# Token weights of the sort moved from VectorE to GpSimd, with VectorE's reciprocals set between its comparisons

### Which function is being tuned?

```python
def reference(x, Wq, ..., macro_w, micro_w, gate_w, up_w, down_w):
    x = x + 0.5 * ffn(layernorm(x)); x = x + attn(layernorm(x)); return x + 0.5 * ffn(layernorm(x))

def ffn(x):                      # 8192 tokens of 128, 4 groups of 2 experts
    macro_scores = sigmoid(xf @ macro_w)
    mv, mi = topk_normalized(macro_scores, 1)       # vals / (sum + 1e-9)
    macro_full = sum(one_hot(mi, 4) * mv[..., None], axis=1)
    micro_scores = sigmoid(einsum('td,gde->tge', xf, micro_w))
    uv, ui = topk_normalized(micro_scores, 2)
    micro_full = sum(one_hot(ui, 2) * uv[..., None], axis=2)
    w = (macro_full[:, :, None] * micro_full).reshape(T, 8)
    h = silu(einsum('td,edf->tef', xf, gate_w)) * einsum('td,edf->tef', xf, up_w)
    return einsum('te,tef,efd->td', w, h, down_w)
```

### Which lines change?

GpSimd gets a new function, `weights`, called ahead of each expert layer. It multiplies the expert scores by the one-hot group, adds them up, and does all of the weights' arithmetic but the exponentials (ScalarE, now in two pieces) and the two reciprocals. These stay on VectorE, which does them after the second and the sixth of its 16 comparison steps, waiting for GpSimd ahead of each. GpSimd now releases the rows to the store. On VectorE, the scans of the positions follow the one-hot directly, and in two places two small dependent chains are interleaved (`mark` counts a result without waiting for it). GpSimd's clearing of the gather buffer, in its `ffn`, now comes after `weights`.

```diff
--- before.py
+++ after.py
@@ -113,6 +113,7 @@
         sig = sb("sig", [P, 3, NT])
         r_a = sb("r_a", [P, NT])
         r_b = sb("r_b", [P, NT])
+        shift = sb("shift", [P, NT])
         cnt_i = sb("cnt_i", [P, GROUPS], I32)
         padded = sb("padded", [P, GROUPS])
         base = sb("base", [P, GROUPS])
@@ -204,6 +205,10 @@
         rt_step = sem("route_step")
         rt_exp_in = sem("route_exp_in")
         rt_exp = sem("route_exp")
+        rt_sums = sem("route_sums")
+        rt_shares = sem("route_shares")
+        rt_norms = sem("route_norms")
+        rt_scales = sem("route_scales")
         rt_onehot = sem("route_onehot")
         rt_rank = sem("route_rank")
         rt_pos = sem("route_pos")
@@ -563,6 +568,31 @@
                     if i == 2:
                         fill_sources(2 * i + 2)
 
+            def weights(r):
+                micro = logits[:, :, GROUPS:NLOG].rearrange("p t (g e) -> p t e g", e=EXPERTS)
+                oh_t = onehot[:, :, :].rearrange("p g t -> p t g")
+                pool.wait_ge(rt_onehot, r + 1)
+                for e in range(EXPERTS):
+                    step(g.tensor_tensor(r_prod[:, :, e, :], micro[:, :, e, :], oh_t, ALU.mult))
+                step(g.tensor_tensor(r_prod[:, :, :, 0:2], r_prod[:, :, :, 0:2], r_prod[:, :, :, 2:4], ALU.add))
+                g.tensor_tensor(sig[:, 1:3, :].rearrange("p e t -> p t e"), r_prod[:, :, :, 0], r_prod[:, :, :, 1],
+                                ALU.add).then_inc(rt_exp_in, 1)
+                pool.wait_ge(rt_exp, r + 1)
+                g.tensor_scalar(sig[:, :, :], sig[:, :, :], 1.0, None, ALU.add).then_inc(rt_sums, 1)
+                pool.wait_ge(rt_shares, r + 1)
+                step(g.tensor_tensor(r_b[:, :], sig[:, 1, :], sig[:, 2, :], ALU.add))
+                step(g.tensor_scalar(r_b[:, :], r_b[:, :], TOP_EPS, None, ALU.add))
+                step(g.tensor_scalar(r_a[:, :], sig[:, 0, :], TOP_EPS, None, ALU.add))
+                g.tensor_tensor(r_a[:, :], r_a[:, :], r_b[:, :], ALU.mult).then_inc(rt_norms, 1)
+                step(g.tensor_scalar(sig[:, 0, :], sig[:, 0, :], 0.5, None, ALU.mult))
+                step(g.tensor_scalar(shift[:, :], rows[:, :, MEAN], -1.0, None, ALU.mult))
+                step(g.tensor_tensor(rows[:, :, MEAN], shift[:, :], rows[:, :, RSTD], ALU.mult))
+                pool.wait_ge(rt_scales, r + 1)
+                step(g.tensor_tensor(r_a[:, :], sig[:, 0, :], r_a[:, :], ALU.mult))
+                for e in range(EXPERTS):
+                    step(g.tensor_tensor(rows[:, :, W0 + e], sig[:, 1 + e, :], r_a[:, :], ALU.mult))
+                pool.sem_inc(rt_rows, 1)
+
             def ffn(r):
 
                 def fetch(s):
@@ -658,8 +688,10 @@
                 attention_loop(pool, iteration)
 
             router()
+            weights(0)
             ffn(0)
             attention()
+            weights(1)
             ffn(1)
 
 
@@ -701,8 +733,10 @@
                 body(NT // 8, 0)
 
             def sort(r):
+                act.wait_ge(rt_onehot, r + 1)
+                s_.activation(sig[:, 0, :], r_max[:, :], ACT.Exp, scale=-1.0)
                 act.wait_ge(rt_exp_in, r + 1)
-                s_.activation(sig[:, :, :], sig[:, :, :], ACT.Exp, scale=-1.0).then_inc(rt_exp, 1)
+                s_.activation(sig[:, 1:3, :], sig[:, 1:3, :], ACT.Exp, scale=-1.0).then_inc(rt_exp, 1)
 
                 def numbers(i, w):
 
@@ -998,10 +1032,14 @@
                 ins.then_inc(rt_step, 1)
                 dve.wait_ge(rt_step, route_count[0])
 
+            def mark(ins):
+                route_count[0] += 1
+                ins.then_inc(rt_step, 1)
+                return route_count[0]
+
             def sort(r):
                 dve.wait_ge(const_done, 1)
                 macro = logits[:, :, 0:GROUPS]
-                micro = logits[:, :, GROUPS:NLOG].rearrange("p t (g e) -> p t e g", e=EXPERTS)
                 oh_t = onehot[:, :, :].rearrange("p g t -> p t g")
 
                 step(v_.tensor_reduce(r_max[:, :], macro, AX_X, ALU.max))
@@ -1013,37 +1051,21 @@
                                       ALU.is_equal))
                 v_.tensor_copy(onehotb[:, :], onehot[:, :, :].rearrange("p g t -> p (g t)")).then_inc(rt_onehot, 1)
 
-                step(v_.tensor_tensor(r_prod[:, :, :, :], micro,
-                                      oh_t.unsqueeze(2).to_broadcast([P, NT, EXPERTS, GROUPS]), ALU.mult))
-                step(v_.tensor_reduce(sig[:, 1:3, :].rearrange("p e t -> p t e"), r_prod[:, :, :, :], AX_X, ALU.add))
-                v_.tensor_copy(sig[:, 0, :], r_max[:, :]).then_inc(rt_exp_in, 1)
-                dve.wait_ge(rt_exp, r + 1)
-                step(v_.tensor_scalar(sig[:, :, :], sig[:, :, :], 1.0, None, ALU.add))
-                step(v_.reciprocal(sig[:, :, :], sig[:, :, :]))
-
-                step(v_.tensor_tensor(r_b[:, :], sig[:, 1, :], sig[:, 2, :], ALU.add))
-                step(v_.tensor_scalar(r_b[:, :], r_b[:, :], TOP_EPS, None, ALU.add))
-                step(v_.scalar_tensor_tensor(r_a[:, :], sig[:, 0, :], TOP_EPS, r_b[:, :], ALU.add, ALU.mult))
-                step(v_.reciprocal(r_a[:, :], r_a[:, :]))
-                step(v_.scalar_tensor_tensor(r_a[:, :], sig[:, 0, :], 0.5, r_a[:, :], ALU.mult, ALU.mult))
-                for e in range(EXPERTS):
-                    step(v_.tensor_tensor(rows[:, :, W0 + e], sig[:, 1 + e, :], r_a[:, :], ALU.mult))
-                step(v_.scalar_tensor_tensor(rows[:, :, MEAN], rows[:, :, MEAN], -1.0, rows[:, :, RSTD], ALU.mult,
-                                             ALU.mult))
-                dve.sem_inc(rt_rows, 1)
-
                 dve.wait_ge(rt_rank, r + 1)
                 total = TOTAL[:, 0:GROUPS * NT].rearrange("p (g t) -> p g t", g=GROUPS)
                 rank = RANK[:, 0:GROUPS * NT].rearrange("p (g t) -> p g t", g=GROUPS)
                 for k in range(GROUPS):
                     ins = v_.tensor_tensor_scan(cum[:, k, :], ones64[:, :], total[:, k, :], 0.0, ALU.mult, ALU.add)
                 step(ins)
-                step(v_.tensor_tensor(place[:, :, :], cum[:, :, :], total, ALU.subtract))
-                step(v_.tensor_tensor(place[:, :, :], place[:, :, :], rank, ALU.add))
-
-                step(v_.tensor_scalar(cnt_i[:, :], cum[:, :, NT - 1:NT].rearrange("p g t -> p (g t)"), float(PAIR - 1), None,
-                                      ALU.add))
-                step(v_.tensor_scalar(cnt_i[:, :], cnt_i[:, :], 8, 8, ALU.logical_shift_right, ALU.logical_shift_left))
+                count_1 = mark(v_.tensor_scalar(cnt_i[:, :], cum[:, :, NT - 1:NT].rearrange("p g t -> p (g t)"),
+                                                float(PAIR - 1), None, ALU.add))
+                place_1 = mark(v_.tensor_tensor(place[:, :, :], cum[:, :, :], total, ALU.subtract))
+                dve.wait_ge(rt_step, count_1)
+                count_2 = mark(v_.tensor_scalar(cnt_i[:, :], cnt_i[:, :], 8, 8, ALU.logical_shift_right,
+                                                ALU.logical_shift_left))
+                dve.wait_ge(rt_step, place_1)
+                place_2 = mark(v_.tensor_tensor(place[:, :, :], place[:, :, :], rank, ALU.add))
+                dve.wait_ge(rt_step, count_2)
                 step(v_.tensor_copy(padded[:, :], cnt_i[:, :]))
                 step(v_.tensor_tensor_scan(base[:, :], ones64[:, 0:GROUPS], padded[:, :], 0.0, ALU.mult, ALU.add))
                 step(v_.tensor_tensor(base[:, :], base[:, :], padded[:, :], ALU.subtract))
@@ -1053,11 +1075,20 @@
                 step(v_.tensor_reduce(posf[:, :], place[:, :, :].rearrange("p g t -> p t g"), AX_X, ALU.add))
                 step(v_.tensor_copy(pos[:, :], posf[:, :]))
                 halves = pos_i[:, :, :].rearrange("p c u -> p (c u)")
-                step(v_.tensor_scalar(halves[:, 0:NT], pos[:, :], 7, None, ALU.logical_shift_right))
-                step(v_.tensor_copy(pos_slot[:, :], halves[:, 0:NT]))
-                step(v_.tensor_scalar(halves[:, 0:NT], pos[:, :], P - 1, None, ALU.bitwise_and))
-                step(v_.tensor_copy(pos_in[:, :], halves[:, 0:NT]))
-
+                slots = mark(v_.tensor_scalar(halves[:, 0:NT], pos[:, :], 7, None, ALU.logical_shift_right))
+                places = mark(v_.tensor_scalar(halves[:, NT:2 * NT], pos[:, :], P - 1, None, ALU.bitwise_and))
+                dve.wait_ge(rt_step, slots)
+                mark(v_.tensor_copy(pos_slot[:, :], halves[:, 0:NT]))
+                dve.wait_ge(rt_step, places)
+                step(v_.tensor_copy(pos_in[:, :], halves[:, NT:2 * NT]))
+
+                def invert_sums():
+                    dve.wait_ge(rt_sums, r + 1)
+                    v_.reciprocal(sig[:, :, :], sig[:, :, :]).then_inc(rt_shares, 1)
+
+                def invert_norms():
+                    dve.wait_ge(rt_norms, r + 1)
+                    v_.reciprocal(r_a[:, :], r_a[:, :]).then_inc(rt_scales, 1)
 
                 def hot(i, w):
                     step_ = HOTS * i + w
```

(8 more changed lines are left out.)

### Where does the old version spend its time?

How to read it: one execution, slowest core, us unless ns; L and a number is a source line. 1 busy time by engine, 2 the same in 40 slices (tenths; PEclk the granted TensorE clock), 3 DMA queues, 4 the chain that set the end, 5 groups by cost and what they waited for, 6 DMA issues and landing times.

```text
span 1063.7 us, 25741 instructions
## 1 busy us (share of the span) xinstructions
PE 872.5 (82%) x8192; PEld 700.1 (66%) x8192; DVE 773.2 (73%) x3662; ACT 660.7 (62%) x1430; POOL 588.3 (55%) x723
## 2 busy tenths in 40 slices
PE   7735999999447898888888888888887269999995
PEld 7724999999414565566555555555564149999895
DVE  5594877777557888887888888788884856666563
ACT  5535767777214676766776677667656167777672
POOL 4104777777333565665555566555433037777774
PEclk9999999999857999999999999999999559999998
DMA  9075111111474333444333334434310441111110
GB/s 288 3 163 111 46 48 52 47 49 46 104 203 112 102 96 88 110 115 112 106 99 98 99 102 121 107 106 112 94 41 1 96 94 45 48 48 50 47 45 23
DMA packets 80044, 92.39 MB, mean 87 GB/s; under 512 B 9668, under 2 KB 70796, under 8 KB 74920
## 3 DMA queue, kind: packets, MB, share of 16 engines
q1 hardware_dynamic: 70952, 73.62, 26.6%
q0 software_dynamic: 8960, 17.14, 6.0%
HBM read 59.15 MB, written 30.48 MB: 84 GB/s over the span
## 4 chain that ended last, share of the span: by engine, by line
PE 36%; DVE 23%; DMA 12%; issue 11%; ACT 10%; POOL 7%; SPq 1%; POOLq 0%; ACTq 0%; DVEq 0%
DVE bank L1183 10%; PE bank L1406 6%; ACT prob L858 4%; POOL prob L573 4%; DMA q_stack<-negmaxT 4%; DMA prob<-token_rows,ids 3%; PE bank L1443 3%; PE bank L1374 3%; PE bank L1375 3%; PE bank L1376 3%; PE bank L1505 3%; DVE maxs L1183 3%; DMA x<-norm_space,ids 2%; PE bank L1321 2%; PE bank L1489 2%
## 5 line engine op out<-in xcount | busy, mean ns | idle before, releaser
L1183 DVE CUSTOM_DVE_ANT_0 bank<-bank,mask_qk 128x256 f32<-128x256 f32 (+1 forms) x1024 | 330.9, 388 | 84.5 <-PE bank L1468 79.2
L624 POOL TENSOR_SCALAR_AFFINE_SELECT prob<-prob 128x512 f32<-128x512 f32 x256 | 158.5, 634 | 203.1 <-ACT prob L858 202.7
L858 ACT ACTIVATE prob<-bank 128x512 f32<-128x512 f32 x384 | 219.4, 606 | 44.3 <-PE bank L1484 29.0
L573 POOL DMA_INDIRECT prob<-token_rows,ids x140 | 145.0, 1036 | 113.6 <-DVE ids L1094 71.3
L1139 DVE TENSOR_TENSOR ffn_space<-ffn_space,bank 128x512 f32<-128x512 f32 x140 | 96.0, 686 | 80.9 <-ACT ffn_space L748 56.0
L1406 PE MATMUL bank<-down_s,ffn_space 128*128 x1120 | 151.1, 278 | 4.5 <-DVE ffn_space L1139 4.3
L1406 PEld LDWEIGHTS bank<-down_s,ffn_space 128*128 128x128 f32 x1120 | 137.7, 192 | 9.0 <-issue 8.5
L1183 DVE DVE_READ_ACCUMULATOR2_ANT maxs<- 128x1 f32 x1024 | 142.1, 139 | 0.0
L1484 PE MATMUL bank<-q_stack,k_stack 98*128 98x256 bf16 x512 | 99.7, 277 | 13.8 <-DMA q_stack<-negmaxT 13.4
L726 ACT ACTIVATE pv_s<-prob 128x128 f32<-128x128 f32 x140 | 66.7, 491 | 65.3 <-DMA prob<-token_rows,ids 65.2
L1468 PE MATMUL bank<-k_stack,q_stack 96*128 96x256 bf16 x512 | 97.4, 283 | 11.9 <-DMA k_stack<-qk_parts 9.5
(11 more groups left out here) (182 smaller groups left out, 1975.9 us busy)
## 6 DMA issues: line engine op xcount, KB each, us to landing
q_stack<-qk_parts SPq DMA_DIRECT2D x32, 576.0 KB
k_stack<-qk_parts SPq DMA_DIRECT2D x96, 192.0 KB
qk_parts<-ffn_space SPq DMA_DIRECT2D x64, 192.0 KB, 2.3
token_rows<-rows SPq DMA_DIRECT2D x16, 528.0 KB, 8.6
rows<-x SPq DMA_DIRECT2D x8, 520.0 KB, 7.3
rows<-in_x SPq DMA_DIRECT2D x8, 512.0 KB, 7.2
prob<-token_rows,ids POOLq DMA_INDIRECT x140, 2.6
x<-norm_space,ids POOLq DMA_INDIRECT x70, 2.3
```

What stands on the lines that cost most here:

```text
L573: g.indirect_dma_start(slot_rows[:, u, :], None, row_dram[r][:, :], bass.IndirectOffsetOnAxis(ap=ids[:, s:s + 1], axis=0), bounds_check=TO ...
L624: g.affine_select(out=some, in_=some, compare_op=ALU.is_ge, fill=0.0, base=0, pattern=[[0, 4], [1, P]], channel_multiplier=-1).then_inc(pr ...
L858: s_.activation(dst, src[:, :], ACT.Exp).then_inc(st_free, 1)
L1183: ins = v_.tensor_tensor_reduce(src[:, j * keys:(j + 1) * keys], src[:, j * keys:(j + 1) * keys], mask_qk[:, 0:keys], 1.0, LEAST, ALU.add, ...
```

### How fast was the old version?

| | before |
|---|---|
| time, median of 3 runs (lowest to highest) | 1063.51 us (1063.02 to 1063.71) |
| profiled execution: its own time, its span | 1065.42 us, 1063.7 us |
| busy: TensorE, VectorE, ScalarE, Pool | 82%, 73%, 62%, 55% of the span |
| first sort: group scores to lists, VectorE | 52.55 to 81.90 us |
| second sort: group scores to lists, VectorE | 831.04 to 860.38 us |
| rows of the first, second sort: first store issued | 61.87 us, 840.35 us |
| first gather of the first, second expert layer | 82.85 us, 861.25 us |

### Faster or slower?

The kernel now needs 1.4% more time.

| | before | changed |
|---|---|---|
| time, median | 1063.26 us | 1076.45 us |
| lowest to highest | 1062.39 to 1063.71 us | 1074.77 to 1080.23 us |
| ratio of the times | 1 | 1.0140, 95% interval 1.0118 to 1.0162 |

The change made the kernel slower: the medians differ by 13.2 us, and the ratio is worth 12.5 to 17.2 us. The profiled execution of the changed kernel took 1075.76 us, with a span of 1074.0 us.

A forecast was written before the change was run, and what follows sets the result against it. Each sort was taken as bounded by VectorE's chain to the lists, with gathers waiting for lists or row store, whichever is later. Losses of 5.1 and 4 us on 1063.5 us gave 1072.6 us, range 1068.5 to 1077.0 us.

The forecast's parts named there:

- Main cause: Both sorts: rows are released later, so the store, not the lists, gates the gathers; 9.1 us slower in all.
- The later release: Second sort: GpSimd releases the rows near 846.7 us, 6.4 us later than before.
- The two pairs of interleaved chains: VectorE, from scans to first comparison: interleaving saves an estimated 0.8 us.
- four steps: VectorE, comparison steps between the two reciprocals: 0.765 us each, 3.1 us together.
- GpSimd's last three operations: GpSimd, after the second reciprocal: three dependent operations of about 0.3 us each, then the rows are released.
- The first sort: Loss in the first sort: taken as 4 us, since the zero fills already delay its gathers.
- The store: Second sort: 18.9 us from the rows' release, allowing gathers at 865.6 instead of 860.4 us; costs about 5.1 us.
- The lists: VectorE's token lists, end of its chain in the sort: about 4.7 us earlier.
- the lists ended last but barely: Second sort before: store's tail near 859.2 us, first gather at 861.25 us, released by the lists.

### Why the direction and the mechanism were right and the size was not

**Main cause, right.** The prediction said that the change takes the weights off VectorE but ties the release of the token rows to two reciprocals that stand between VectorE's comparison steps, so that the store of the rows, and no longer the lists of token numbers, lets the expert layer's first gather go. So it came. Counted from the cast of the one-hot groups, with which both kernels begin this work, the rows are released after 15.1 us (6.8 us before), the store then takes 18.7 us in the first sort and 17.9 us in the second, and the first gather, which was released by the lists before, is released by the store: 6.9 us later in the first sort and 6.2 us later in the second, 13.1 us together, beside a measured 13.2 us. Two experiments show that this is the cause. With the store alone put back about as far, in the kernel before, the time was 1081.46 us beside the changed kernel's 1081.95 us on the same chip. With the rows released first and all else of the change in place (the true weights left out), the kernel was faster than before, 1059.10 us against 1063.76 us. A third agrees, less sharply: with the reciprocals earlier, and so the release 3.9 us earlier, the two gathers came 4.9 us earlier together, and the loss was 0.83% (0.55% to 1.11%) instead of 1.40% (1.18% to 1.62%).

**The size, wrong.** The forecast was +9.1 us, in a range of +5.0 to +13.5 us. The medians differ by 13.2 us, at the upper end of that range; by the ratio it is +14.9 us (12.5 to 17.2), beyond it. At the gathers 4.0 us were missing: 2.9 us in the first sort, put at 4 us, and 1.1 us in the second, put at 5.1 us. These terms were mis-sized:

- The later release. It was put 6.4 us later than before; it was 8.3 us, in both sorts. Of the missing 1.9 us, in the second sort, 0.8 us lie ahead of the first comparison, 0.4 us between it and the second reciprocal, 0.7 us in GpSimd's last operations and the gaps between them.
- Where these 1.9 us come from. The two pairs of interleaved chains were to save 0.8 us from scans to first comparison. Alone, on the kernel before, they do (4.64 us instead of 5.45 us). In the changed kernel it is 5.54 us, with GpSimd's products and sums beside them: a VectorE operation on 4 numbers took 0.57 us instead of 0.17 us. The comparisons that follow the first reciprocal slowed too: four steps took 3.5 us, at 0.765 us each they would be 3.1 us. And GpSimd's last three operations, put at 0.3 us each from a 128-column one of 0.40 us, took 0.52 us and twice 0.43 us for 64 columns beside the comparisons; operations of that size took 0.37 us beside reductions and casts. The prediction took VectorE's durations from a sort in which GpSimd did nothing.
- The first sort. It was put at 4 us because the zero fills (of the attention's buffers, behind the store in its queue) already delayed its gathers. It was 6.9 us. Before, the lists released the first gather of that sort too, 0.95 us after their end, and from it to the first scatter of results it took 21.7 us before and 21.8 us in the changed kernel: the fills took up none of the delay.
- The store. It was put at 18.9 us from the release; it took 17.9 us in the second sort. There this took back, by luck, 1.0 us of the 1.9 us that the release was later. In the first sort, with 18.7 us, it took back only 0.2 us.
- The lists. They were put 4.7 us earlier; they came 3.3 us earlier, as the first comparison and the comparisons after the first reciprocal were late. This cost nothing, as the store was the gate.

The prediction's statement that the lists ended last but barely is borne out: with 0.8 us taken off the lists alone the store became the releaser, and the time stayed (ratio 0.9993). So a shorter chain on VectorE had next to nothing to give as long as the store began no earlier.

The slowing has a pattern. Beside GpSimd's operations, adding the group base to the positions (both inputs in SBUF) took 0.60 us instead of 0.42 us, while subtracting the totals, which lie in PSUM, took 0.41 us beside 0.42 us before. The Trainium skill, page "SBUF — State Buffer", section "Who interferes with whom", says that a VectorE instruction with two SBUF inputs contends with a GpSimd instruction that reads SBUF; these rows agree. It adds copies, casts and tensor_scalar operations that enter a two-port mode: the count on 4 numbers, a tensor_scalar, went from 0.17 to 0.57 us, which fits if it ran in one, and no run here shows that. What the lines do show is when these short operations end: in the changed kernel's second sort three of them (two counts and the cast behind them) end at 839.84, 840.53 and 841.02 us, each 0.02 to 0.03 us after the GpSimd operation that began before them, at 839.81, 840.50 and 841.00 us. So each looks held until that operation is through.

GpSimd's products of the one-hot groups took 2.08 us for two operations of 256 columns, where VectorE had done the 512 columns in 1.03 us. The Trainium skill, page "GPSIMD Engine Reference", section "Elementwise — side-by-side cycle accounting", gives 1.96 times VectorE's time for a two-input addition of 2,048 elements; the rows here have 2.0, with VectorE at work beside GpSimd. This was not what cost the time: GpSimd's sums were ready at 842.14 us, and VectorE turned to their reciprocal at 845.50 us, after the second comparison.

**What a single profile hides.** The changed kernel's profiled execution is only 10.3 us longer in span than that of before. Its second sort began 3.86 us later than that of before, although its first expert layer issued its last scatter of results 7.6 us later. So the attention stage was shorter in this execution. From that last scatter to the one-hot cast the eight profiles have 548.5 to 555.7 us (the kernel with the store alone late has 552.8 and 555.7 us), so single spans differ by more than the terms that are to be told apart. The sum over both sorts from the traces (13.1 us) and the medians (13.2 us) agree; that one span doesn't.

**Left open.** From the first store to the first gather, where the store was the gate, it took 18.8 to 21.5 us in different profiles, of one kernel too (21.5 and 19.8 us in the first sort with the store alone late). In the first sort it was longer than in the second of the same execution in all six of these profiles, by 0.1 to 1.8 us; in the changed kernel the zero fills are issued there from 82.69 us on, while the store lasts until 88.84 us. What sets these times was not tried.

### What carries over to other kernels?

Before work is taken off the engine that ends last, look at what else the next stage waits for, and how late that ends: here a store ended level with the lists to within about 1 us, so no more than that could be won by earlier lists alone, and of the 8.3 us by which its start moved, 6.9 and 6.2 us were lost. Release a long transfer first and fill its latency with computing; a result that a transfer waits for does not belong behind work that can run beside the transfer. When work moves to GpSimd beside a busy VectorE, take the durations of both from rows where both were at work, not from rows where each was alone.

### What did the runs show of the hardware that was not expected?

- VectorE's operations on 4 numbers, 0.17 us with GpSimd idle, took 0.57 us, and 0.82 to 0.84 us in the run with the rows released first, beside GpSimd's two-input products. The same chain of VectorE from scans to first comparison took 4.64 us with GpSimd idle, 5.54 us with GpSimd's products begun ahead of the scans, and 6.42 us with the products begun during the scans.
- The slowing is mutual: the four GpSimd operations behind the first reciprocal, on 64 columns, took 0.46 to 0.58 us beside VectorE's comparisons (two bf16 inputs) and 0.36 to 0.37 us in the run with the reciprocals earlier, where they lay beside the last product of the positions, its reduction, casts and shifts.
- The store of 4.3 MB in rows of 528 bytes took 18.8 to 21.5 us from first issue to the gather that it released, although the kernels differ in nothing about the store but its start, and one and the same kernel gave 21.5 and 19.8 us in the first sort.
